# Cross-attention with a mixture of experts: norm statistics and one-hot rows spread over batches, and another order of work in the router's tail

### Which function is being tuned?

```python
# 16 sequences of 128 tokens, width 256, 16 heads; 8 experts, hidden width 1024, 2 experts per token
x = x + cross_attention(layernorm(x), ctx, wq, bq, wk, bk, wv, bv)
z = layernorm(x)
scores, idx = top_k(softmax(z @ Wg + bg), 2)
w = one_hot(idx) * scores / (sum(scores) + 1e-8)
y = 0
for e in range(8):
    y += w[e] * (gelu(z @ W1[e] + b1[e]) @ W2[e] + b2[e])
x = x + y
```

### What does the change do?

Four things are done. (1) The parts of the first norm's statistics end at batches 1, 4, 6, 9, 12, 14, 16 and no longer at 1, 4, 8, 12, 16: two batches before group 0, then 3, 3, 2 and 2 behind the residuals of its four batches; before, four batches ahead and 4, 4, 0, 0. (2) In the loop's routing the third piece makes the one-hot rows of two picks and the fourth those of six; before, four and four. (3) In the tail GpSimd makes the eight `hot_s` rows, the ranks are ahead of the weights, and the item counts come behind the lists. (4) The first gather takes its indices from `ids_get` itself, and TensorE and ScalarE wait for `lists` behind the first item's turn.

```diff
-    ln1_ends = [0, 1] + list(range(U, NB + 1, U))
+    ln1_ends = [0, 1, U, U + 2, U + 5, U + 8, U + 10, NB]
...
@@ tensor: tail
             rank_group(NU - 1)
             pe.wait_ge(run_s, 1)
             pe.matmul(ps[:, PT, 0:NE], ones_bf[:], picks[:], start=True, stop=True).then_inc(cnt_ps, 1)
+            pe.wait_ge(slots_hot, 1)
             place_ids(NU)
...
+            turn_item(1)
             pe.wait_ge(lists, 1)
-            turn_item(1)
...
@@ scalar: normalise
-                early = isinstance(b, int) and b < 2 * U
-                act.wait_ge(rstd_done, [i for i, end in enumerate(ln1_ends) if end > b][0] if early else NU + 1)
+                early = isinstance(b, int) and b < U + 3
+                act.wait_ge(rstd_done, [i for i, end in enumerate(ln1_ends) if end > b][0] if early else len(ln1_ends) - 1)
...
@@ scalar: expert stage
+            act.wait_ge(xt_ps, 1)
+            act.copy(xT_hi[:], ps[:, OB, :].rearrange("p (c n) -> p c n", c=DC)).then_inc(xt_hi, 1)
             act.wait_ge(lists, 1)
             act.wait_ge(b2_in, 16)
-            act.wait_ge(xt_ps, 1)
-            act.copy(xT_hi[:], ps[:, OB, :].rearrange("p (c n) -> p c n", c=DC)).then_inc(xt_hi, 1)
...
@@ vector: body, route
-                    elif u + 2 < NU:
+                    else:
                         ln1_stats(u + 3)
...
-                    one_hots(q, 0)
+                    one_hots(q, range(2))
                 else:
-                    one_hots(q, 1)
+                    one_hots(q, range(2, TOPK * U))
...
-            def one_hots(q, k):
-
-                for u in range(U):
-                    dve.tensor_scalar(hot_s[:, k * U + u, :], iota_s[:], slot_f[:, k, u:u + 1], None, ALU.is_equal)
-                    m = dve.tensor_scalar(hot_c[:, k * U + u, :], iota_c[:], col_f[:, k, u:u + 1],
+            def one_hots(q, picks_of, slots=True):
+
+                for i in picks_of:
+                    k, u = i // U, i % U
+                    if slots:
+                        dve.tensor_scalar(hot_s[:, i, :], iota_s[:], slot_f[:, k, u:u + 1], None, ALU.is_equal)
+                    m = dve.tensor_scalar(hot_c[:, i, :], iota_c[:], col_f[:, k, u:u + 1],
                                           tok1[:, bass.ds(q * U + u, 1)], ALU.is_equal, ALU.mult)
...
@@ vector: tail
             route_pick(last)
+            did(dve.tensor_tensor(pick_sums[:, 0], pick_sums[:, 0], pick_sums[:, 1], ALU.add))
+            settle()
+            dve.tensor_tensor(picks[:], run[:], pick_sums[:, 0], ALU.add).then_inc(run_s, 1)
             route_terms(last)
-            route_sums()
-            dve.tensor_copy(cnt_f[:], picks[:]).then_inc(run_s, 1)
             route_ranks(last)
 
             did(dve.tensor_reduce(rank[:], ohr[:], AX_X, ALU.add))
+            did(dve.tensor_reduce(top[:], oht[:], AX_X, ALU.add))
+            settle()
+            did(dve.tensor_copy(rank_i[:], rank[:]))
+            did(dve.tensor_tensor(den[:], top[:, 0, :], top[:, 1, :], ALU.add))
+            settle()
+            did(dve.tensor_scalar(slot_i[:], rank_i[:], P - 1, None, ALU.bitwise_and))
+            did(dve.tensor_scalar(tile_i[:], rank_i[:], 7, None, ALU.arith_shift_right))
+            settle()
+            dve.tensor_copy(slot_f[:], slot_i[:]).then_inc(slots_s, 1)
+            did(dve.scalar_tensor_tensor(col_f[:], code[:], -float(TPE), tile_i[:], ALU.mult, ALU.add))
             did(dve.scalar_tensor_tensor(den[:], ex_sum[:], 1e-8, den[:], ALU.mult, ALU.add))
             settle()
...
             route_weights(last)
-            route_columns()
-            for k in range(TOPK):
-                one_hots(last, k)
...
-            (the item counts, from dve.wait_ge(cnt_ps, 1) to pe_plan: ten instructions)
+            one_hots(last, range(TOPK * U), slots=False)
             route_add(NU)
             dve.wait_ge(ids_s, NU + 1)
...
-            dve.scalar_tensor_tensor(ids_put[:], ids[:], -1.0, ids_f[:], ALU.add, ALU.add).then_inc(lists, 1)
+            did(dve.scalar_tensor_tensor(ids_put[:], ids[:], -1.0, ids_f[:], ALU.add, ALU.add))
+            (the item counts, the same ten instructions; the last one, pe_plan, signals lists)
...
@@ gpsimd: body, tail
-                    if isinstance(q, int) and q == 0 and u + 2 < NU:
+                    if isinstance(q, int) and q == 0:
                         ln1_rstd(u + 3)
...
+            pool.wait_ge(ids_ps, NU)
+            pool.wait_ge(slots_s, 1)
+            for k in range(TOPK):
+                for u in range(U):
+                    m = pool.tensor_scalar(hot_s[:, k * U + u, :], iota_s[:], slot_f[:, k, u:u + 1], None, ALU.is_equal)
+            m.then_inc(slots_hot, 1)
             pool.wait_ge(gets_listed, 1)
...
-            def get_rows():
+            def get_rows(index=get_idx):
                 for half in range(2):
                     pool.indirect_dma_start(rows[half][:], None, table,
-                                            bass.IndirectOffsetOnAxis(get_idx[:, half:half + 1], 0)
+                                            bass.IndirectOffsetOnAxis(index[:, half:half + 1], 0)
                                             ).then_inc(gat, 16)
...
-            next_rows(1, 0)
+            pool.wait_ge(xt_sb, 1)
+            get_rows(ids_get)
+            pool.tensor_copy(get_idx[:], ids_get[:, 0:2]).then_inc(idx_s, 1)
             pool.wait_ge(lists, 1)
```

More of the change, by code:

```diff
@@ L260, in build_xattn_moe @@
         hot_done = sem("onehots_done")
+        slots_s = sem("last_slots_done")
+        slots_hot = sem("last_slot_onehots_done")
         ids_ps = sem("ids_in_psum")
@@ L825, in _ @@
             PER_GROUP = 3 * U + ROUTE_STEPS
-            FIRST_GROUP = 3 * U + (NU - 2) * 2 * U
+            FIRST_GROUP = 3 * U + 2 * (NB - ln1_ends[3])
             step = [0]
@@ L1060, in first_of_equals @@
                 settle()
-            def one_hots(q, k):
-                for u in range(U):
-                    dve.tensor_scalar(hot_s[:, k * U + u, :], iota_s[:], slot_f[:, k, u:u + 1], None, ALU.is_equal)
-                    m = dve.tensor_scalar(hot_c[:, k * U + u, :], iota_c[:], col_f[:, k, u:u + 1],
+            def one_hots(q, picks_of, slots=True):
[4 more added lines that the diff above has]
+                    m = dve.tensor_scalar(hot_c[:, i, :], iota_c[:], col_f[:, k, u:u + 1],
                                           tok1[:, bass.ds(q * U + u, 1)], ALU.is_equal, ALU.mult)
-                if k == TOPK - 1:
+                if i == TOPK * U - 1:
                     m.then_inc(hot_done, 1)
@@ L1130, in _ @@
             route_pick(last)
+            did(dve.tensor_tensor(pick_sums[:, 0], pick_sums[:, 0], pick_sums[:, 1], ALU.add))
+            settle()
+            dve.tensor_tensor(picks[:], run[:], pick_sums[:, 0], ALU.add).then_inc(run_s, 1)
             route_terms(last)
-            route_sums()
-            dve.tensor_copy(cnt_f[:], picks[:]).then_inc(run_s, 1)
             route_ranks(last)
             did(dve.tensor_reduce(rank[:], ohr[:], AX_X, ALU.add))
+            did(dve.tensor_reduce(top[:], oht[:], AX_X, ALU.add))
[8 more added lines that the diff above has]
+            did(dve.scalar_tensor_tensor(col_f[:], code[:], -float(TPE), tile_i[:], ALU.mult, ALU.add))
             did(dve.scalar_tensor_tensor(den[:], ex_sum[:], 1e-8, den[:], ALU.mult, ALU.add))
             settle()
-            did(dve.tensor_copy(rank_i[:], rank[:]))
             did(dve.reciprocal(inv_den[:], den[:]))
             settle()
-            did(dve.tensor_scalar(tile_i[:], rank_i[:], 7, None, ALU.arith_shift_right))
-            did(dve.tensor_scalar(slot_i[:], rank_i[:], P - 1, None, ALU.bitwise_and))
             route_weights(last)
-            route_columns()
-            for k in range(TOPK):
-                one_hots(last, k)
+            one_hots(last, range(TOPK * U), slots=False)
+            route_add(NU)
+            dve.wait_ge(ids_s, NU + 1)
+            dve.tensor_scalar(ids_get[:], ids[:], -1.0, 0.0, ALU.add, ALU.max).then_inc(gets_listed, 1)
+            did(dve.tensor_scalar(ids_f[:], ids[:], 0.0, float(SKIP), ALU.is_equal, ALU.mult))
+            dve.wait_ge(gets_listed, 1)
+            settle()
+            did(dve.scalar_tensor_tensor(ids_put[:], ids[:], -1.0, ids_f[:], ALU.add, ALU.add))
             dve.wait_ge(cnt_ps, 1)
@@ L1167, in _ @@
             settle()
[L1168 to L1175, removed]
-            dve.scalar_tensor_tensor(ids_put[:], ids[:], -1.0, ids_f[:], ALU.add, ALU.add).then_inc(lists, 1)
+            dve.scalar_tensor_tensor(pe_plan[:], more_items[:], 2.0, last_full[:], ALU.mult, ALU.add).then_inc(lists, 1)
             g = dve.alloc_register("dve_item")
```

### Where does the old version spend its time?

How to read it: one execution, slowest core, us unless ns; L and a number is a source line. 1 busy time by engine, 2 the same in 40 slices (tenths; PEclk the granted TensorE clock), 3 DMA queues, 4 the chain that set the end, 5 groups by cost and what they waited for, 6 DMA issues and landing times.

```text
span 442.4 us, 12755 instructions
## 1 busy us (share of the span) xinstructions
PE 390.5 (88%) x4378; PEld 365.4 (83%) x4379; DVE 296.3 (67%) x825; ACT 233.4 (53%) x497; POOL 200.9 (45%) x258
## 2 busy tenths in 40 slices
PE   4898989989999965159899999999999999999990
PEld 3787868878888854149799999999999999999990
DVE  4576546777787776828456866866859586866550
ACT  3466764556666442017344844845757474845440
POOL 4255351111111110076644765775766766566732
PEclk9999997999999995559999999999999999999995
DMA  7961111111111011051833173282171713233221
GB/s 217 394 239 39 37 38 37 39 49 48 49 36 27 26 47 29 2 179 62 243 43 50 31 228 58 36 240 47 38 236 28 245 31 50 31 48 48 44 34 15
DMA packets 32279, 37.81 MB, mean 85 GB/s; under 512 B 7220, under 2 KB 28664, under 8 KB 32120
## 3 DMA queue, kind: packets, MB, share of 16 engines
q1 hardware_dynamic: 22592, 26.94, 18.0%
q0 software_dynamic: 9024, 10.16, 13.4%
q10 hardware_dynamic: 632, 0.31, 0.3%
HBM read 28.93 MB, written 10.55 MB: 89 GB/s over the span
## 4 chain that ended last, share of the span: by engine, by line
PE 68%; DVE 13%; issue 9%; POOL 4%; ACT 3%; DMA 2%; POOLq 1%; ACTq 0%; DVEq 0%
PE ps L598 9%; PE ps L599 9%; PE ps L603 9%; PE ps L615 7%; PE ps L616 7%; PE ps L614 7%; DVE negmax L866 4%; PE ps L583 2%; PE ps L408 2%; PE ps L441 2%; PE ps L432 2%; PE ps L414 2%; PE ps L447 2%; PE ps L423 1%; PE ps L475 1%
## 5 line engine op out<-in xcount | busy, mean ns | idle before, releaser
L778 ACT ACTIVATE h_chunk<-ps,bias_now 128x256 f32<-128x256 f32 x168 | 79.2, 475 | 96.2 <-PE ps L603 81.1
L1340 POOL DMA_INDIRECT out<-yw,put_idx x48 | 84.3, 1757 | 28.7 <-issue 19.4
L598 PE MATMUL ps<-xT_hi,w_hi 128*128 128x256 f32 x336 | 87.7, 283 | 1.3 <-ACT xT_hi L814 0.8
L599 PE MATMUL ps<-xT_hi,w_lo 128*128 128x256 f32 x336 | 87.1, 281 | 0.0
L614 PE MATMUL ps<-w_hi,hT_lo 128*128 128x256 f32 x296 | 84.2, 285 | 0.0
L615 PE MATMUL ps<-w_lo,hT_hi 128*128 128x256 f32 x296 | 82.6, 279 | 0.0
L616 PE MATMUL ps<-w_hi,hT_hi 128*128 128x256 f32 x296 | 82.5, 279 | 0.0
L603 PE MATMUL ps<-xT_lo,w_hi 128*128 128x256 f32 x336 | 67.0, 281 | 0.0
L598 PEld LDWEIGHTS ps<-xT_hi,w_hi 128*128 128x128 f32 x336 | 63.9, 190 | 2.4 <-ACT xT_hi L814 1.2
L599 PEld LDWEIGHTS ps<-xT_hi,w_lo 128*128 128x128 f32 x336 | 63.9, 190 | 0.0
L1223 DVE TENSOR_TENSOR hT_lo<-h_chunk,hT_hi 128x512 fp32r<-128x512 f32 x84 | 58.3, 694 | 2.9
(11 more groups left out here) (178 smaller groups left out, 670.2 us busy)
## 6 DMA issues: line engine op xcount, KB each, us to landing
w_raw<-in_L_ffn_W SPq DMA_DIRECT2D x16, 1024.0 KB, 7.8
ctxT<-in_ctx SPq DMA_DIRECT2D x16, 128.0 KB, 2.2
out<-x SPq DMA_DIRECT2D x16, 128.0 KB, 1.7
token_table<-xn SPq DMA_DIRECT2D x16, 128.0 KB, 1.7
x_all<-in_x SPq DMA_DIRECT2D x1, 1536.0 KB, 9.2
b_bc<-in_L_ffn_b SPq DMA_DIRECT2D x1, 1024.0 KB, 13.6
out<-yw,put_idx POOLq DMA_INDIRECT x48, 4.0
rows<-token_table,get_idx POOLq DMA_INDIRECT x44, 3.0
```

The source lines that it names most:

```text
L598: pe.matmul(hidden, w_hi[:, c, :], xT_hi[:, c, :], start=(c == 0), stop=False)
L599: pe.matmul(hidden, w_lo[:, c, :], xT_hi[:, c, :], start=False, stop=False)
L778: act.activation(h_chunk[:, f % 4, :], ps[:, f % 4, 0:ITEM], ACT.Gelu_apprx_tanh, bias=bias_now[par][:, f:f + 1]).then_inc(h_act, 1)
L1340: pool.indirect_dma_start(out_rows, bass.IndirectOffsetOnAxis(put_idx[:, half:half + 1], 0), yw[half][:], None, bounds_check=N - 1, oob_is ...
```

### How fast was the old version?

| | |
|---|---|
| median of 3 runs | 443.73 us |
| the profiled execution | 444.12 us, its span 442.4 us |
| TensorE busy | 390.5 us (88%) |
| VectorE busy | 296.3 us (67%) |
| ScalarE busy | 233.4 us (53%) |
| GpSimd busy | 200.9 us (45%) |
| mean granted TensorE clock | 0.948 of full speed |
| chain that ended last | TensorE 68%, VectorE 13%, issue 9%, GpSimd 4% |

### What did the forecast say?

A chain of waits through VectorE, TensorE and GpSimd was taken as the bound: statistics lose 0.5 us, one-hot rows gain 0.75, the tail 0.5, in all 0.75 less, so 443.0 us. Forecast 442.9 us, range 440.6 to 445.0.

### Faster or slower?

Slower: a run takes 0.55% more time than it did.

| | kernel before | changed kernel |
|---|---|---|
| median of 16 runs | 445.72 us | 447.29 us |
| lowest to highest | 442.54 to 451.02 us | 444.54 to 450.17 us |
| ratio, 95% interval | | 1.0055, 1.0034 to 1.0077 |
| profiled execution, its span | 444.12 us, 442.4 us | 448.72 us, 447.0 us |

The change makes the kernel slower by about 0.55%. Ratios, and the means of runs further on, leave out as disturbed the runs that lie more than 1.5% above the fastest of the same kernel, here 450.11 and 451.02 us of the kernel before; with these two the medians differ by only 1.57 us (0.35%).

The account below looks back on a forecast made before the run.

Parts of the forecast that it names:

- What the chain gains or loses shows in the end time almost one to one: Chain of waits through VectorE, TensorE and GpSimd: its changes reach the end time, as TensorE's expert stage keeps its length.
- The statistics lose 0.5 us: Group 0: statistics spread behind the residuals, at 0.35 us a batch plus about 0.1 us aggregate, lose 0.5 us in sum.
- The two new batches behind the third residual: Group 0: two batches of statistics, 1.0 us, while TensorE has other work; loss put at 0.35 us.
- the two behind the fourth: Group 0's end: two batches of statistics ahead of the row maxima TensorE waits for; 1.0 us more.
- Two one-hot rows fewer gain 0.75 us in group 2 and nothing in group 1: Loop's third piece: two pairs of one-hot rows, 0.38 us each, leave it; 0.75 us gained in group 2 only.
- The term for group 1: Loop, group 1: TensorE sets the pace, so moving the one-hot rows gains nothing.
- GpSimd's slot rows take 0.55 us each and gain nothing: Tail: eight `hot_s` rows on GpSimd at 0.55 us end near 185.15 us, VectorE's before at 184.70: no gain.
- the way to slower that the prediction named: Tail: GpSimd rows at 0.8 us, list 2 us late, group-0 loss 1 us: 445.5 us; chance of slower 0.15.
- The list, put 0.1 us sooner: Tail: with the counts out of the way, the list is added near 186.2 us and not 186.40: 0.1 us.
- The first gather some 0.4 us sooner: Tail: the first gather, without its index copy, starts some 0.4 us sooner.
- 0.5 us were summed for the tail: Tail: the list 0.1 us sooner and the first gather some 0.4 us sooner, 0.5 us gained in sum.

Follow-up runs that it names:

- the filled kernels: Unread TensorE products added in pauses: kernel before with 39, 0.9992; statistics and one-hot rows moved, with 39, 0.9999, or with three in one pause, 0.9999.

### Why was the prediction wrong?

The forecast was 442.9 us (440.6 to 445.0), a small gain; measured were 447.29 us and 0.55% more. In that comparison the kernel before itself had a median of 445.72 us and not the 443.73 us of the first three runs, so 2.0 us of the distance to the forecast are not the change's. The forecast was said to lean to the slower side of its sum of 443.0 us, but it lies 0.1 us below it.

The main cause of the slower time: with the statistics and the one-hot rows both moved, TensorE spends more time at its lower clock, and loses more by it than the shorter work gains. With these two parts alone the kernel ran at 1.0054 of the kernel before (1.0030 to 1.0077), with the tail's parts alone at 1.0002. The time at the lower clock (2 x (1 - mean granted clock) x span) rose from 46.4 to 52.3 us on the mean of the runs with the two parts. Among runs of one and the same kernel on that chip, 1 us more of it went with 0.34 us more time; by that an estimated 2.0 of the 2.14 us belong to it. In the trace of the changed kernel the clock fell at 160.7 us, 1.1 us behind a pause of 1.74 us in the last group, in which TensorE waits for the row maxima of batch 15; in the kernel before only at 167.3 us. With three idle products added in that pause to the two parts, the low-clock time was 47.5 us against 46.5 in the kernel before, and the ratio 0.9999 (0.9969 to 1.0029). This points to the pause but does not show it, as that pair ran on another chip, where the two parts without added products were not timed.

- **"What the chain gains or loses shows in the end time almost one to one", the expert stage keeping its length.** This step failed. The row maxima of batch 14 came 0.94 us earlier, as the sum wanted, but the last logits came 1.82 us later, and from the first product to the end it took 251.2 us and not 248.0. Both stretches hold longer low-clock time: from 160 to 166 us the granted clock was 0.56 and not 1.00, from 206 to 225 us 0.91 and not 1.00. Other traces show the same step failing: with the one-hot rows alone moved, the first product came 1.5 us earlier, and from there to the end it took 250.6 us. The forecast had no term for the clock.
- **The statistics lose 0.5 us.** The place was right, the size was not: the row maxima behind the first group came 1.0 us later, of which 0.2 us is a later start of the first batch. The two new batches behind the third residual, put at 0.35 us, cost 1.1 us; the two behind the fourth, put at 1.0 us, cost 0.5 us. But the loss was given back: with the statistics alone moved, the row maxima of batch 15 start at 158.05 us against 157.95, and the ratio is 0.9987 (0.9958 to 1.0017).
- **Two one-hot rows fewer gain 0.75 us in group 2 and nothing in group 1.** The term for group 1 was wrong. With these rows alone moved, the row maxima of batch 8 start at 92.18 us and not at 93.21 us. Those of batch 12, in group 2, gain another 0.7 us (129.12 against 130.83 us), near the forecast. The first product came at 192.84 us and not at 194.36 us, 1.5 us earlier, of which 0.2 us is an earlier start of the first batch. The end time did not move (1.0002): the low-clock time was 3.7 us longer.
- **GpSimd's slot rows take 0.55 us each and gain nothing.** Right in size: eight took 4.66 us, 0.58 us each, so the way to slower that the prediction named, rows of 0.8 us, did not happen. The list, put 0.1 us sooner, was added 11.42 us behind the last logits and not 11.34. The opening of the Trainium skill's page "GPSIMD Engine Reference" calls VectorE roughly two times faster for elementwise arithmetic. Here such a row took 0.58 us on GpSimd and 0.25 us on VectorE, which began its next instruction after 0.16 us, so for this small row the gap is wider.
- **The first gather some 0.4 us sooner.** Nearly: 0.32 us, counted from the last logits. The first product came 0.34 us sooner, where 0.5 us were summed for the tail. But it was not kept. The index copy had only moved behind the gather, and the first scatter came 17.29 us behind the last logits and not 17.18. GpSimd issues the gathers of the next items behind the scatters. With the tail's parts alone the ratio was 1.0002.

What stays open: why the clock falls behind this pause with both parts moved and with neither alone. In the traces the pause is 1.74 us in the two kernels with both parts, where the clock fell at 160.7 and 161.1 us, and 1.68 us in the kernel before and in the kernels with the statistics, the one-hot rows or the tail alone, where it fell no sooner than 166.2 us. These are single executions, and no run varied the length of the pause by so little. It is also open where the 5.9 us lie: the traced run of the two parts alone had the early fall, but the clock was up again from 164.6 us, and the run had no more than 47.0 us of low-clock time. Another place is the pause for the third item's gather. The clock fell there in the changed kernel (pause 2.45 us), with the one-hot rows alone (2.27 us) and with the tail alone (2.23 us), but not in the kernel before (2.13 us) and not with the two parts alone (2.40 us). Last, the two parts together without added products were timed on one chip, each part alone and the filled kernels on another. So it is not shown that the added products took a loss away there, nor that each part alone would lose nothing on the first chip.

### What carries over to other kernels?

Where TensorE works close to its pauses, read the granted clock beside the chain. Here moved work brought VectorE's row maxima of the last group 0.9 us forward, and the kernel became 2 us longer, with 6 us more time at the lower clock. Compare the mean granted clock of all runs, not of one trace: over the runs it was 0.948 before and 0.941 with the two parts moved, but the traced run of these two parts had 0.947. Moving a copy behind a transfer on the same engine only moved its cost to the transfer after it: the first gather came 0.32 us sooner, the first scatter 0.11 us later.

### What did the hardware show that was not expected?

- In both traces with a pause of 1.74 us, followed by some 1 us of short turns, the clock fell 1.1 and 1.4 us behind it, and the next 32 products took 2.09 us where they took 1.17 us. With the pause filled to 0.25 us it did not fall there.
- Low-clock time costs only where TensorE is what the others wait for. Of the 2.09 us of these 32 products 0.92 us are the price of the lower clock. The Trainium skill, "TensorE: Matmul & The Clock Gate", section "Terms", puts the penalty at about the throttled time times one less the clock ratio, here half. These products come near it. It does not hold for the tail: with its pauses filled the kernel before had 20 us less low-clock time and the same time (0.9992). Over whole runs of the kernel before, 1 us of low-clock time went with 0.34 us on one chip and with 0.27 us and less on the other.
- Runs of one and the same kernel spread over 4 to 6 us, and those with the lower mean clock are mostly the longer ones: with parts 1 and 2, the statistics and the one-hot rows, from 444.62 us at 0.948 to 448.53 us at 0.939.
